# Four repairs between the stages of a graph network, and a last node pass that gathers only nodes with edges

## The diff under test

In the last node pass GpSimd's gather is given a bound: an index behind the table is skipped, and the buffer keeps what it held. A table "present" (1 for a node with edges, else 0) is made at the start of the pass, the four buffers are cleared once before the first gather, and ScalarE multiplies each gathered row by its entry, four batches ahead, before VectorE reads it. Four repairs go with it. The edge pass clears one slot of its sums instead of eight. In edge passes with a matrix the wait for the gathered head row stands behind the carry product, not ahead of it. Edge passes and node passes of the second layer and of the GCN use the table with 256 columns instead of 260, and the constant rows that the last pass needs are written in the attention pass. The square root and the reciprocal of the node degrees move from the end of the first node pass to the start of the fourth. In the four normalising node passes VectorE takes three of the six rows of the last full batch from ScalarE.

```diff
@@ -156,6 +156,7 @@
...
         batch_out = [counter(f"batch_out{k}") for k in range(BSLOTS)]
+        tail_out = counter("tail_out")
         sum_ready = [counter(f"sum_ready{k}") for k in range(PAIRS)]
...
@@ -902,7 +903,7 @@
...
                 def _(dve):
-                    link(dve, dve.memset(acc[:, :, :], 0.0))
+                    link(dve, dve.memset(acc[:, SLOTS - 1, :], 0.0))
                     dve.memset(headrow[:, :], 0.0).then_inc(ready.sem, 1)
...
@@ -956,12 +957,14 @@
...
                         all_tiles(dve, (0, add))
-                    dve.wait_ge(put_head.sem, put_head.at(16))
                     dve.wait_ge(pe_step.sem, pe_step.at(1))
+                    if matrix is None:
+                        dve.wait_ge(put_head.sem, put_head.at(16))
                     if matrix is not None:
...
                         dve.wait_ge(pe_step.sem, pe_step.at(3))
+                        dve.wait_ge(put_head.sem, put_head.at(16))
                         link(dve, dve.tensor_tensor(headrow[:, 0:D], headrow[:, 0:D], ps[:, 3, 0:D], ALU.add))
...
@@ -1098,6 +1101,10 @@
...
+                if kind == "gat":
+                    present = sb("present", [P, NT], F32, tmp)
+                    masked = relw_ready
+
                 def relation_tiles(n):
...
@@ -1110,6 +1117,10 @@
...
                     return a[NBATCH * BATCH:N, :]
+
+                def shared_rows(n):
+
+                    return R // 2 if norm and isinstance(n, int) and n == NBATCH - 1 else 0
...
@@ -1125,6 +1136,8 @@
...
                 def _(pool):
+                    if kind == "gat":
+                        pool.wait_ge(ready.sem, ready.at(1))
                     for n in range(NBATCH + 1):
...
@@ -1135,7 +1148,8 @@
...
                                 out=inp[s][0][0:pp, q, :], out_offset=None, in_=ins[0][0][:, :],
-                                in_offset=bass.IndirectOffsetOnAxis(ap=o.ends[0:pp, n * R + q:n * R + q + 1], axis=0)).then_inc(gathered[s].sem, 16)
+                                in_offset=bass.IndirectOffsetOnAxis(ap=o.ends[0:pp, n * R + q:n * R + q + 1], axis=0),
+                                bounds_check=EP - 1 if kind == "gat" else None, oob_is_err=kind != "gat").then_inc(gathered[s].sem, 16)
...
@@ -1201,7 +1215,7 @@
...
                         act.wait_ge(acc_ready[s].sem, acc_ready[s].at(i + 1))
-                        for q in range(r):
+                        for q in range(r - shared_rows(n)):
                             last = act.activation(u[s][0:pp, q, 0:D], u[s][0:pp, q, 0:D], ACT.Identity,
...
@@ -1212,8 +1226,18 @@
...
                         act.wait_ge(batch_out[s].sem, batch_out[s].at(i + 1))
+                        if shared_rows(n):
+                            act.wait_ge(tail_out.sem, tail_out.at(1))
                         act.nop(nofuse=True)
                         act.dma_start(view(target, n, pp, r), u[s][0:pp, 0:r, :].rearrange("p r d -> p (r d)")).then_inc(stored[s].sem, 16)
+
+                    def mask(i, s, n, pp, r):
+
+                        ag = inp[s][0]
+                        act.wait_ge(gathered[s].sem, gathered[s].at(i * (16 * R) + 16 * r))
+                        for q in range(r):
+                            last = act.activation(ag[0:pp, q, :], ag[0:pp, q, :], ACT.Copy, scale=present[0:pp, bass.ds(n * R + q, 1)])
+                        last.then_inc(masked[s].sem, 1)
...
@@ -1221,21 +1245,22 @@
...
+                    if kind == "conv":
+                        act.activation(cnt_nodes[:, :], cnt_nodes[:, :], ACT.Sqrt, bias=ones[:, 0:1]).then_inc(act_step.sem, 1)
+                        act_step.close(1)
                     if kind == "sage":
...
                         batches(act, (1, deviate), (0, normalise), (0, store))
+                    elif kind == "gat":
+                        act.wait_ge(ready.sem, ready.at(1))
+                        batches(act, (4, mask), (3, copy_out), (1, deviate), (0, normalise), (0, store))
                     else:
...
                         act.wait_ge(stored[s].sem, stored[s].at(16 * rounds(s)))
-                    if kind == "sage":
-                        s = NBATCH % BSLOTS
-                        act.wait_ge(acc_ready[s].sem, acc_ready[s].at(rounds(s)))
-                        act.activation(cnt_nodes[:, :], cnt_nodes[:, :], ACT.Sqrt, bias=ones[:, 0:1]).then_inc(act_step.sem, 1)
-                        act_step.close(1)
...
@@ -1243,7 +1268,10 @@
...
                         dve.wait_ge(load[s].sem, load[s].at((i + 1) * (16 * ninp)))
-                        dve.wait_ge(gathered[s].sem, gathered[s].at(i * (16 * R) + 16 * r))
+                        if kind == "gat":
+                            dve.wait_ge(masked[s].sem, masked[s].at(i + 1))
+                        else:
+                            dve.wait_ge(gathered[s].sem, gathered[s].at(i * (16 * R) + 16 * r))
                         if kind == "gat":
...
@@ -1326,10 +1354,27 @@
...
                                                  ALU.mult, ALU.mult).then_inc(acc_ready[s].sem, 1)
+                        m = shared_rows(n)
+                        if m:
+                            dve.wait_ge(acc_ready[s].sem, acc_ready[s].at(i + 1))
+                            for q in range(r - m, r):
+                                last = dve.tensor_scalar(u[s][0:pp, q, 0:D], u[s][0:pp, q, 0:D], scale[0:pp, s, q, 0:1], scale[0:pp, s, q, 1:2],
+                                                         ALU.mult, ALU.add)
+                            last.then_inc(tail_out.sem, 1)
...
                         link(dve, dve.memset(cnt_nodes[:, :], 0.0))
+                    if kind == "gat":
+                        link(dve, dve.memset(present[:, :], 0.0))
+                        link(dve, dve.tensor_copy(present[:, 0:NT - 1], o.ends[:, 0:NT - 1]))
+                        link(dve, dve.tensor_copy(present[0:REST, NT - 1:NT], o.ends[0:REST, NT - 1:NT]))
+                        link(dve, dve.tensor_scalar(present[:, :], present[:, :], float(EP), None, ALU.is_lt))
+                        for s in range(BSLOTS):
+                            link(dve, dve.memset(inp[s][0][:, :, :], 0.0))
+                        dve.sem_inc(ready.sem, 1)
                     if kind == "conv":
+                        dve.wait_ge(act_step.sem, act_step.base)
+                        link(dve, dve.reciprocal(dinv[:, :], cnt_nodes[:, :]))
                         for s in range(BSLOTS):
...
@@ -1345,9 +1390,6 @@
...
                     batches(dve, *work)
-                    if kind == "sage":
-                        dve.wait_ge(act_step.sem, act_step.base)
-                        link(dve, dve.reciprocal(dinv[:, :], cnt_nodes[:, :]))
...
@@ -1372,10 +1414,14 @@
...
                 if norm:
+                    tail_out.close(1)
                     for c in (deviation, var_ready, rstd_ready):
...
                     own_step.close(2 * (NBATCH + 1))
+                    ready.close(1)
+                    for s in range(BSLOTS):
+                        masked[s].close(rounds(s))
...
@@ -1439,6 +1485,7 @@
...
                 def _(sp):
+                    sp.dma_start(seg[EP:EP + P, :], no_sum[:, :]).then_inc(load[0].sem, 16)
                     for n in range(T):
...
@@ -1447,6 +1494,7 @@
...
                             sp.wait_ge(c.sem, c.at(16 * ((ITERS + 1 - h) // 2)))
+                    sp.wait_ge(load[0].sem, load[0].at(16))
...
@@ -1593,6 +1641,7 @@
...
                     c.close(ITERS)
+                load[0].close(16)
                 ready.close(2)
...
@@ -1606,17 +1655,17 @@
...
-        edge_pass("e1", ed, x1, D, seg_d, DW, w_rel, rel=rel_w[0], without=no_sum)
-        node_pass("n1", ed, ((seg_d, DW), (x1, D)), y1, "rgcn1", matrix=mats["root1"])
-        edge_pass("e2", ed, y1, D, seg_d, DW, w_rel, rel=rel_w[1])
+        edge_pass("e1", ed, x1, D, seg_s, D, w_rel, rel=rel_w[0])
+        node_pass("n1", ed, ((seg_s, D), (x1, D)), y1, "rgcn1", matrix=mats["root1"])
+        edge_pass("e2", ed, y1, D, seg_s, D, w_rel, rel=rel_w[1])
         rel_scope.close()
-        node_pass("n2", ed, ((seg_d, DW), (y1, D), (x1, D)), x2, "rgcn2", matrix=mats["root2"], bias=bias3["bias2"])
+        node_pass("n2", ed, ((seg_s, D), (y1, D), (x1, D)), x2, "rgcn2", matrix=mats["root2"], bias=bias3["bias2"])
...
-        edge_pass("e4", ed, x3, DW, seg_d, DW, None)
-        node_pass("n4", ed, ((seg_d, DW), (x3, DW)), y3, "gcn", matrix=mats["g1"])
+        edge_pass("e4", ed, x3, DW, seg_s, D, None)
+        node_pass("n4", ed, ((seg_s, D), (x3, DW)), y3, "gcn", matrix=mats["g1"])
         attention_pass("e5", seg_d)
...
```

## The program it belongs to

```python
edge_index = jnp.stack([src, dst])          # 25000 edges, 50000 nodes, D = 256; dst = 50000 * u**2 with u uniform
x = _layernorm(x + _L0_gnn_ref(...))        # SAGE:  mean of x[src] over dst @ W_l.T + b_l + x @ W_r.T, relu, + x
x = _layernorm(x + _L1_gnn_ref(...))        # RGCN twice: per-relation means, block-diagonal W, + x @ root + bias
x = _layernorm(x + _L2_gnn_ref(...))        # conv: mean over src of (x @ W + b)[dst]
x = _layernorm(x + _L3_gnn_ref(...))        # GCN, then GAT, both with a self loop at every node

def _gat_conv(x, W, a_src, a_dst, b, src, dst, n):
    xw = x @ W
    e = jax.nn.leaky_relu((xw @ a_src)[src] + (xw @ a_dst)[dst], 0.2)
    m = jax.ops.segment_max(e, dst, num_segments=n)
    ex = jnp.exp(e - m[dst])
    s = jax.ops.segment_sum(ex, dst, num_segments=n)
    alpha = ex / (s[dst] + 1e-16)
    agg = jax.ops.segment_sum(alpha[:, None] * xw[src], dst, num_segments=n)
    return agg + b
# last layer: x = relu(_gcn_conv(...)); x = relu(_gat_conv(...))
```

## Where the time went without the edit

| what | value |
|---|---|
| median of three executions (lowest, highest) | 6649.1 us (6642.34, 6653.65) |
| the profiled execution's own time | 6634.22 us |
| its span in the profile | 6632.4 us, mean granted TensorE clock 0.806 |
| busy: PE, PEld, DVE, ACT, POOL | 66%, 48%, 67%, 40%, 71% |
| 5976 to 6308 us (the last node pass runs in this stretch and to the end): PE, DVE, ACT, POOL busy | 256.87, 232.97, 153.00, 221.36 us |
| the same stretch: granted clock, DMA share, transfers | 0.90, 0.90, 324 GB/s |

### One profiled run, no edit

How to read it: one execution, slowest core, us unless ns; L and a number is a source line. 1 busy time by engine, 2 the same in 40 slices (tenths; PEclk the granted TensorE clock), 3 DMA queues, 4 the chain that set the end, 5 groups by cost and what they waited for, 6 DMA issues and landing times. The chain is left out here.

```text
span 6632.4 us, 99980 instructions
## 1 busy us (share of the span) xinstructions
PE 4408.2 (66%) x20833; PEld 3170.1 (48%) x20833; DVE 4426.2 (67%) x12127; ACT 2636.0 (40%) x6493; POOL 4699.6 (71%) x4787
## 2 busy tenths in 40 slices
PE   7776544498898989989989989000008880005988
PEld 3322111377786767767767767000007770004666
DVE  8666554877888865558867766455436666666776
ACT  1332222355664223332245555344433332333555
POOL 3776777476777877778877757677677767776664
PEclk9575555799998999999999999555559995557999
DMA  1001000367995559975599966798668984557998
GB/s 20 2 2 12 2 2 14 102 203 259 304 307 170 144 182 302 306 256 145 143 346 397 393 222 200 274 307 309 204 202 299 307 289 145 153 154 275 362 350 293
DMA packets 559148, 1385.95 MB, mean 209 GB/s; under 512 B 162837, under 2 KB 321234, under 8 KB 559042
## 3 DMA queue, kind: packets, MB, share of 16 engines
q0 software_dynamic: 206240, 498.61, 26.3%
q1 hardware_dynamic: 296066, 578.31, 25.8%
q10 hardware_dynamic: 56736, 308.03, 11.5%
HBM read 913.84 MB, written 470.69 MB: 209 GB/s over the span
## 5 line engine op out<-in xcount | busy, mean ns | idle before, releaser
L1136 POOL DMA_INDIRECT in_n<-seg_d,ends_d x1955 | 1898.9, 971 | 687.0 <-issue 571.2
L1192 ACT COPY xT_n<-ps_n 128x512 f32<-128x512 f32 x975 | 509.1, 594 | 1373.9 <-PE ps_n L1153 1373.9
L1166 PE MATMUL ps_n<-w_g,xT_n 128*128 128x256 f32 x3128 | 761.9, 394 | 56.5 <-DVE u_n L1276 55.8
L1205 ACT ACTIVATE u_n<-u_n,scale_n 128x256 f32<-128x256 f32 x1564 | 796.6, 595 | 1.4 <-ACT u_n L1205 1.4
L1166 PE MATMUL ps_n<-w_root,xT_n 128*128 128x256 f32 x3128 | 765.4, 395 | 45.6 <-DVE u_n L1295 45.1
L1166 PEld LDWEIGHTS ps_n<-w_g,xT_n 128*128 128x128 f32 x3128 | 584.0, 193 | 185.6 <-issue 102.9
L1166 PEld LDWEIGHTS ps_n<-w_root,xT_n 128*128 128x128 f32 x3128 | 587.0, 194 | 174.1 <-issue 88.3
L1295 DVE TENSOR_TENSOR u_n<-ps_n,in_n 128x512 f32<-128x512 f32 x588 | 402.9, 685 | 383.0 <-DMA in_n<-seg_d,ends_d 231.6
L1153 PE MATMUL ps_n<-ident,in_n 128*128 128x128 f32 x3910 | 487.1, 275 | 83.9 <-DVE in_n L1256 43.5
L634 POOL DMA_INDIRECT sorted_lo<-outrec_lo,to_lo x400 | 385.5, 964 | 221.1 <-ACT to_lo L567 188.5
L1015 PE MATMUL ps_e<-acc_e,carry_d 128*128 128x260 f32 x8 | 3.3, 502 | 782.0 <-DVE acc_e L935 781.3
(11 more groups left out here) (366 smaller groups left out, 9868.1 us busy)
## 6 DMA issues: line engine op xcount, KB each, us to landing
in_n<-x SPq DMA_DIRECT2D x195, 768.0 KB
in_n<-x SPq DMA_DIRECT2D x130, 780.0 KB
x<-u_n ACTq DMA_DIRECT2D x130, 768.0 KB
y<-u_n ACTq DMA_DIRECT2D x130, 768.0 KB
in_n<-y SPq DMA_DIRECT2D x130, 768.0 KB
seg_d<-acc_e SPq DMA_DIRECT2D x600, 130.0 KB
seg_d<-res_e SPq DMA_DIRECT2D x400, 130.0 KB, 3.1
x<-u_n ACTq DMA_DIRECT2D x65, 780.0 KB
```

The source lines that it names most:

```text
L1136: pool.indirect_dma_start(out=inp[s][0][0:pp, q, :], out_offset=None, in_=ins[0][0][:, :], in_offset=bass.IndirectOffsetOnAxis(ap=o.ends[0 ...
L1166: last = pe.matmul(out_ps[0:pp, g, q * D:(q + 1) * D], xT[:, s % 2, g, z:z + pp], matrix[:, c, :], start=(bias is None and c == 0), stop=( ...
L1192: last = act.copy(xT[:, s % 2, g, 0:m * D], turn_ps[:, g, 0:m * D])
L1205: last = act.activation(u[s][0:pp, q, 0:D], u[s][0:pp, q, 0:D], ACT.Identity, bias=scale[0:pp, s, q, 1:2], scale=scale[0:pp, s, q, 0:1])
```

## Timing with the edit

The kernel now needs 1.8% more time.

The kernel became slower: 6767.86 us median (6763.32 to 6768.85) against 6648.15 us (6642.34 to 6653.65), a ratio of 1.0184, 95% interval 1.0170 to 1.0198. That is 120 us, under 2% but far outside the spread of either kernel, and 129 us in the spans of the two profiled executions (6632.4 us before, 6761.5 us after).

The account below looks back on a forecast made before the run. A loop between TensorE and VectorE was taken to bound the last node pass, where the change mainly acts. Sum: 6649 - 23 (transfer wait) + 10 (later start) - 14 (repairs) = 6622 us; 6580 to 6648 in 8 of 10 cases.

Parts of the forecast that it names:

- ScalarE has room for six masking copies a batch, so it fits: Last node pass: six masking copies of 0.508 us, together 3.05 us, fit ScalarE's 4.13 us wait for transposes, under 1 over.
- The prediction's other way: Last pass: masking at 0.8 us a row makes ScalarE's transpose copies late, 0.6 us a batch; near 6675 us; slower 0.12.
- A loop between TensorE and VectorE binds the last pass; skipping rows takes most of VectorE's wait for transfers away, 0.35 us a batch, 23 us: Last node pass: skipping rows without edges saves 0.5 of 3.2 MB a batch, about 0.35 us over 65 batches, 23 us.
- TensorE's wait for the joining instruction: Last node pass: 0.80 us a batch; about 0.32 us plus two hand-overs stays, the rest comes from VectorE being late.
- Clearing and masking delay the start by about 10 us: Ahead of the last pass's first gather: clearing four 128x1560 buffers, with the first masking, costs some 10 us once.
- The repairs save 14 us: Normalising moved off ScalarE at four tails 5 us, carry product beside head gather 5, square root 1, narrower rows 3.
- the 3 us given to narrower rows: Rows of 1024 instead of 1040 bytes shorten the 231.6 us wait for gathered rows by 1.5% at most, 3 us.

## Afterwards

### Why the prediction was wrong

The measured outcome, 120 us slower, has one main cause: the place of the masking in ScalarE's program order. With a lead of four it stands behind the normalising and the store of an older batch, and VectorE needs it at once. That closes a loop through three engines, which in the trace takes 21.74 and 22.63 us by turns for two batches, 11.1 us each, where the last pass took 8.9 us a batch before. Issuing the same masking one batch earlier gave 6625.34 us against 6767.86 us (the kernel before took 6638.2 us beside the first and 6648.15 us beside the second); issuing it a little later, right behind the copies of the transposes, gave 7220.8 us. Those two runs differ from the change in the order of ScalarE's stages alone.

Point by point:

- *ScalarE has room for six masking copies a batch, so it fits.* This is the step that failed. The price was no higher than forecast (3.05 us forecast; six copies of 0.498 us, which overlap in the trace and keep ScalarE busy 90.8 us for 36 batches, 2.52 us each), and the room was there (4.13 us of waiting less 3.05 leaves 1.08 us, not under 1): with the masking one batch earlier ScalarE was busy 326 of 400 us and the batch took 8.7 us. But room is not the condition. The prediction compared idle time with added work, and did not follow what the new stage waits for and who waits for it. ScalarE's 4.13 us of waiting a batch in the kernel before lay ahead of the copies of the transposes, that is, behind the place where the masking was put in. The prediction's other way, ScalarE late with its copies of the transposes because masking costs more work than priced (0.8 us a row), also went by the amount of work only, and its 6675 us was far too low. The Trainium skill's page "PSUM — Partial Sum Buffer", section "Engine vs sequencer instructions", states the premise: "ScalarE/VectorE/GpSimdE queues are strict FIFO." The trace agrees: of 36 maskings in 400 us, 27 began after a wait put down to ScalarE's own normalising and none after a wait for a gather.
- *A loop between TensorE and VectorE binds the last pass; skipping rows takes most of VectorE's wait for transfers away, 0.35 us a batch, 23 us.* The wait did go: from 62.3 us in 400 us with the repairs alone to nothing with the skipping and no masking. The size was off: the chain of that execution ran at 8.71 us a batch, against 8.9 us before, so 0.18 us, or 12 us over 65 batches. In the kernel before, transfers of x made up 40.6% of the chain from 6100 to 6500 us and the matmuls of the product 27.9%, so that loop did not bind alone; with the skipping it does, at 8.7 us a batch. The prediction let TensorE's wait for the joining instruction fall from 0.80 to about 0.45 us a batch; it was still 0.65 us (29.7 us for 46 joins). Part of the 12 us goes into the later start: from GpSimd's store of the head row, near the end of the pass before, to the end took 617.0 us with the repairs alone and 615.5 us with the skipping and no masking.
- *Clearing and masking delay the start by about 10 us.* Right: from the first load of the pass to its first transposes 14.2 us before, 23.9 us after, 9.7 us more.
- *The repairs save 14 us.* Borne out as a sum: alone they took the kernel from 6638.2 to 6622.15 us, 16 us, 10 to 23 us by the interval of the ratio. How it divides among the four was not tried. No run shows the 3 us given to narrower rows: the wait for gathered rows that was to shrink was 231.6 us before and 220.9 to 249.7 us in the five profiled kernels with the narrower table.
- *The clock was not in the forecast.* In the loop TensorE stands idle 3.15 or 3.29 us ahead of every second product, and the product that follows starts at the lower of its two levels: its first eight matmuls took 3.71 and 3.34 us in the chain of two rounds, where the same eight take 1.92 us otherwise. The granted clock of the stretch was 0.88, a mixture of 1.2 and 2.4 GHz, against 1.00 in the kernel before. In the round of 21.74 us the lower level adds 1.7 us (0.60 instead of 0.32 and 3.34 instead of 1.92), and about 2.7 us in the round of 22.63 us (0.60, 3.71, 0.54 and 2.38 instead of 0.32, 1.92, 0.32 and 1.92), so about 20 us would remain without it, 10.0 us a batch: still more than 8.9 us, but about half of the 2.2 us lost a batch. This share is worked out from the trace and was not isolated by a run; the clock came back to 1.00 when the order alone was changed.

Why the better order still gains no more than the repairs (6625.34 and 6622.15 us) can be read at its start: with the masking five batches ahead, the maskings of the first three batches, and so the gathers of all three, stand ahead of the first copies of the transposes. There the first product came 14.0 us after the first transposes (6025.77 to 6039.73), against 2.8 us without a masking. From GpSimd's store of the head row to the end this kernel took 622.4 us, against 615.5 us with the skipping and no masking and 617.0 us with the repairs alone. That the late start is what costs the difference is likely, as both run at 8.7 us a batch later on, but no run isolates it.

### What to carry to other kernels

Before a stage is added to an engine that works in program order, follow one round: what stands ahead of it in that order, who waits for its output, and by how many batches that round advances. Its length over that number of batches is a floor for the batch, however much idle time the engine shows. When all engines wait for each other and none is full, try the lead of one stage before taking work out.

The Trainium skill's page "Perfetto Trace Analysis", section "Identifying the Most-Contended Engine", calls the engine with the highest occupancy the most contended one (TensorE and the transfers are judged by measures of their own) and says to optimise it first. Here the measurement decides otherwise: no engine was full in the slow kernel, and with ScalarE's occupancy raised from 260 to 326 us in 400, by order alone, the kernel became 2% faster (6767.86 to 6625.34 us).

### What the runs showed of the hardware that was not expected

A masking copy (one scale from a column, 128x260) took 498 ns, a normalising instruction (scale and bias from columns, 128x256) 599 ns: with one column more and four elements fewer it takes 101 ns longer. The two also differ in their function, which no run separates. The Trainium skill's page "ScalarE: Activation LUTs", section "What ACT_TABLE_LOAD costs", gives about 93 ns for each such operand, and these two rows agree roughly, with 101 ns between them.

GpSimd's gather does not become shorter when about two thirds of its rows (an estimate, from how the destinations are drawn) are skipped: 949 ns without the bound, 1021 ns with it and no masking. What falls is the traffic, from 339 to 282 GB/s in the same 400 us.
